# Two-layer decoder on eight cores: the query rows' decays multiplied by GpSimd a group ahead, and cross attention's context fetched during the recurrence

## The chip, the cores and the metric

One Trainium2 chip, all 8 of its cores, each with 2 of the 16 samples (128 tokens of 256 numbers each). The cores share nothing. The metric is the device time of the slowest core in microseconds (us).

## What is computed

Two decoder layers in float32, each of self attention, cross attention and a feed-forward part, all with a layer norm ahead and a residual sum behind. What matters here is the first layer's self attention, a gated recurrence over 16 heads of 128 x 128 states, and the cross attention behind it:

```python
def step(S, xs):
    q_t, k_t, v_t, a_t, b_t = xs
    Sk = jnp.einsum('bhvk,bhk->bhv', S, k_t)
    S = a_t[..., None] * S - (b_t[..., None] * (Sk - v_t))[..., None] * k_t[:, :, None, :]
    o_t = jnp.einsum('bhvk,bhk->bhv', S, q_t)
    return (S, o_t)
...
x = x + _L0_attn_ref(_layernorm(x, axis=-1), ...)
x = x + _L0_xattn_ref(_layernorm(x, axis=-1), ctx_2048, mask_Bx1x2048_fk1, mask_Bx1x2048_fk1, ...)
```

The decay a_t is a vector over the value index, one for each row of the state.

## The kernel before

Each engine has its program written out by hand, one block of code per engine and stage, with counting semaphores (`Count`: `rise` on an instruction, `wait` on an engine) as the only order between them. A new stage begins behind a barrier of all engines (`nc.Block()`).

`layer0_attention` (L186) first projects the 16 heads, then runs the recurrence. A lane is a sample and head, 32 on a core; a value index is a partition. The 128 tokens go in 32 groups of N = 4; four groups are a chunk of 16 tokens, eight a block of 32. `n` is the group, `x` its place in the block, `m` the chunk, `k` the block. The states are never formed: for each group the values `u` that it adds are solved from products of keys with keys (`KIND_K`) and of queries with keys (`KIND_Q`), and the decays between tokens.

Group by group, VectorE does this (loop at the end of its program):

- `base` (L610, L613): takes what TensorE weighed for the older tokens, times a decay, from the group's values. It waits for TensorE (`weighed`, or `far_psum` at a block's start);
- `solve` (L621, L624): three steps within the group, in PSUM (`un`, 4 tokens x 32 lanes);
- `age` (L636): `un` times the decay up to the group's end, `u_aged`, for which TensorE (turn, L1243) and GpSimd wait;
- `lift_queries` and `reduce_later` (L647 to L665): products that depend on the place in the block;
- `query` (L701, L704, L706): the products of the queries with the group's values. L701 spreads `un` over three target tokens, each with the decays between (`aged_u`, 3 x 96 elements per partition); L704 makes the group's last token; L706 multiplies the rows of queries, `rows[..., KIND_Q]`, by `aged_u`. TensorE sums them (`sum_queries`, L1153) behind `q_multiplied`;
- `weigh_rows` (L585): the rows of keys of the next group times the same decays, for its `solve`;
- once per chunk, L713, the scaling by the norm.

`rows` holds four groups' products in turn, the same in every partition; SyncE fetches each by a broadcast DMA (L476) once the group four before is through with it. `between` holds the decays between tokens of a group, 3 rows x 96, made by GpSimd once per chunk (L785).

GpSimd goes through its own list per group: `age_older` (L854 to L864) behind `u_aged`; from block 1 on `lift_far_queries` (L897), for which TensorE's far product (`add_far`, L1153 on `a_dots`) waits, which stands ahead of `sum_queries` in TensorE's order; the next chunk's decays (L785, L793 to L821), its spread keys (L830, L835), and the gating (L890). At the places 1, 3 and 5 TensorE turns older slots (L1166) before a boundary, after place 2 it begins a half level's weighing, after places 0 and 4 it has the variance (L1290).

`dots`, 6144 numbers per partition, first holds far products; SyncE lays them out by `lay_far` (48 DMAs, L487) in groups 4 to 7, and then its start takes `packed_u`, `far_kq` and, at the end, the output weights `wo` (L499).

`layer0_cross` (L1381) follows: SyncE issues eight loads in `load_cross0` (mask, six small tensors, context), waits for all, then issues the scales and layer 1's weights. TensorE waits for all eight and makes keys (L1656) and values (L1660, L1661) from the context, which need no norm, then queries (L1665) from the normed rows. VectorE makes the norm (L112 to L126), two products of the mask (L1525, L1526), spreads the keys (L1478, twice) and masks the queries (L1483); the first scores (L1618) wait for the queries. The expansion waits for ScalarE's rows of masks (L1548).

Of the kernel before, what the change touches and what calls it, by code (L numbers as in the profile page):

```python
# [74 lines left out]
SEMAPHORES = 256  # L75

# [58 lines left out]

class Weights:


    def __init__(self, nc, stack, g):
# [11 lines left out]
        self.cross0 = tensors(("c0_mask_col", "head_rows8", "c0_bias_qk", "c0_w_qk", "c0_wv", "c0_bias_v"))  # L151
        self.cross0_mask = s.sb("c0_mask", [P, B, D])
        self.ctx = s.sb("ctx", [P, B, D])
# [3 lines left out]
        self.cross0_loaded, self.scales_loaded = s.sem("cross0_loaded"), s.sem("scales_loaded")  # L157
# [7 lines left out]

    def load_cross0(self, sp):
        sp.dma_start(self.cross0_mask[:], self.dram["c0_mask"].partition_broadcast(P)).then_inc(self.cross0_loaded, 16)
        self.load(sp, self.cross0, self.cross0_loaded)
        sp.dma_start(self.ctx[:, :, :], self.dram["ctx_2048"].rearrange("b t d -> t b d")).then_inc(self.cross0_loaded, 16)
        self.cross0_all = 16 * (len(self.cross0) + 2)  # L170
# [15 lines left out]
def layer0_attention(nc, g):  # L186
# [25 lines left out]
    with ExitStack() as st:  # L212
# [18 lines left out]
        dots = s.sb("dots", [P, LANES, 2, FAR])  # L231
# [25 lines left out]
        aged_u = flat(head[1], "p x b t -> p (x b t)", 9 * LANES).rearrange("p (r y) -> p r y", r=3)  # L257
# [36 lines left out]
        def counts(name, by=1):  # L294
# [25 lines left out]
        weighted, solving, u_aged, q_lifted, reduced, u_spread, q_multiplied = (counts(k) for k in (  # L320
            "weighted", "solving", "u_aged", "q_lifted", "reduced", "u_spread", "q_multiplied"))
# [117 lines left out]

        def wait_far_laid(eng):  # L440

            for k in range(1, BLOCKS):
                far_laid[k].wait(eng, 2 * k * PACK)

        with nc.Block() as block:

            @block.sync
            def _(sp):
# [58 lines left out]
            def _(dve):  # L507
# [69 lines left out]
                def weigh_rows(n):  # L577

                    m, x = divmod(n, PER_CHUNK)
                    if n < MADE:  # L580
                        rows_made.wait(dve, n + 1)
                    else:
                        rows_loaded[n % DEPTH].wait(dve, n // DEPTH + (n % DEPTH >= MADE))
# [171 lines left out]
            def _(pool):  # L755
# [156 lines left out]
                for n in range(GROUPS):  # L912
# [1500 lines left out]
```

## Time and profile before

| what | us |
|---|---|
| runs shown: median (lowest to highest of 3) | 759.14 (738.25 to 759.38) |
| profiled execution, its own time | 735.7 |
| span of its slowest core (core 3) | 733.8 |
| spans of the eight cores | 726.8 to 733.8 |
| busy on core 3: PE / DVE / ACT / POOL | 611.7 / 404.4 / 279.3 / 212.4 |

The profile is one execution. PE is TensorE, DVE VectorE, ACT ScalarE, POOL GpSimd, SP SyncE; an `Lnnn` is a line of the kernel. A group's row ends with the idle time ahead of its instructions and what ended it. `bank` is PSUM; `a_head`, `a_beta`, `a_wbuf`, `a_acc` and `a_past` are rooms of the projection that the recurrence uses again (`a_head` for the query products and weighed keys, `a_dots` for far keys and queries). PEclk 1.00 is TensorE's upper level, 2.4 GHz, 0.50 its lower, 1.2 GHz.

### The profile page before, as it was taken

To read this page: it belongs to the slowest core of one execution; us is meant where nothing else is said; L and a number is where in the kernel's file an instruction comes from. 1 tells how busy PE (TensorE), PEld (TensorE's weight loads), DVE (VectorE), ACT (ScalarE), POOL (GpSimd) and SP (SyncE) were. 2 spreads that over 40 slices of the span, in tenths; PEclk is the share of its full clock that TensorE was granted. 3 is DMA by queue.
4 is the path that set the end of the run, shared out by engine and by line. 5 is a ranking of instruction groups with operands and counts; after the bars stand their busy time and mean duration, and the time that the engine had idled before them with its cause. 6 is when DMAs were issued, how large, how long until landed. Compare 5 with 4: busy or idle time off the path is not lost. (4 is left out here: it accounts for less than half of the span.)

```text
span 733.8 us, 10810 instructions; the slowest of 8 cores (726.8 to 733.8 us)
## 1 busy us (share of the span) xinstructions
PE 611.7 (83%) x3708; PEld 435.5 (59%) x3708; DVE 404.4 (55%) x1272; ACT 279.3 (38%) x790; POOL 212.4 (29%) x343
## 2 busy tenths in 40 slices
PE   2999998777888878987668979699787896299997
PEld 1777775545646646755455545588545553277775
DVE  3686666578787798679323575311364673332222
ACT  1665564514613723533305566311061662111110
POOL 0133445855676597252010660000101000000000
PEclk9999998698577798578695798799868999599999
DMA  5334441656212212123019700492000000000000
GB/s 119 112 116 148 130 150 45 136 88 145 88 57 87 87 59 87 58 82 119 1 40 138 201 1 2 188 335 80 1 1 1 1 2 9 19 0 1 1 0 15
DMA packets 29072, 54.06 MB, mean 74 GB/s; under 512 B 17973, under 2 KB 19895, under 8 KB 27960
## 3 DMA queue, kind: packets, MB, share of 16 engines
q1 hardware_dynamic: 29018, 53.37, 25.5%
q8 instruction: 30, 0.49, 0.3%
q14 instruction: 24, 0.20, 0.1%
HBM read 50.47 MB, written 1.44 MB: 71 GB/s over the span
## 5 line engine op out<-in xcount | busy, mean ns | idle before, releaser
L534 DVE SCALAR_TENSOR_TENSOR a_acc<-bank,a_scalars,a_acc 128x254 f32<-128x254 f32 (+2 forms) x144 | 59.2, 471 | 30.9 <-ACT a_acc L955 30.6
L1117 PE MATMUL bank<-a_xnT,a_wbuf 128*128 128x256 f32 x320 | 74.1, 388 | 0.0
L1117 PEld LDWEIGHTS bank<-a_xnT,a_wbuf 128*128 128x128 f32 x320 | 61.7, 195 | 9.7 <-issue 1.5
L1153 PEld LDWEIGHTS bank<-a_head,a_beta 128*128 128x128 f32 x256 | 43.6, 250 | 5.3 <-DVE a_head L706 4.0
L2123 DVE TENSOR_TENSOR e_hidden<-e_gated,bank 128x256 f32<-128x256 f32 x28 | 11.8, 421 | 63.3 <-PE bank L2184 63.3
L1153 PE MATMUL bank<-a_head,a_beta 128*128 128x128 f32 (+3 forms) x256 | 42.7, 324 | 1.6 <-DVE a_head L706 1.6
L2139 ACT ACTIVATE e_gated<-bank 128x256 f32<-128x256 f32 x28 | 10.8, 384 | 73.6 <-PE bank L2176 71.4
L769 POOL TENSOR_TENSOR a_head<-a_head,a_beta 128x256 f32<-128x256 f32 x16 | 12.9, 807 | 78.1 <-ACT a_head L973 78.1
L2190 PE MATMUL bank<-g_moe_down,e_hidden 128*128 128x256 f32 x112 | 31.4, 404 | 0.5 <-DVE e_hidden L2123 0.5
L1192 PE MATMUL bank<-a_spread_near,a_xn 64*128 64x128 f32 (+1 forms) x128 | 26.5, 508 | 5.9 <-ACT a_xn L1014 5.0
L2176 PE MATMUL bank<-e_xnT,w_moe_gate 128*128 128x256 f32 x112 | 30.7, 398 | 0.0
L2176 PE MATMUL bank<-e_xnT,w_moe_up 128*128 128x256 f32 x112 | 29.7, 389 | 0.0
L1875 ACT ACTIVATE c_probs<-c_probs,c_low 128x128 f32<-128x128 f32 x64 | 24.8, 389 | 8.8 <-DVE c_low L1794 8.7
L2118 DVE TENSOR_TENSOR m_hidden<-m_gated,bank 128x256 f32<-128x256 f32 x16 | 6.7, 421 | 38.1 <-ACT m_gated L2139 38.1
L1243 PE MATMUL bank<-g_ident,a_aged 128*128 128x128 f32 x28 | 10.2, 365 | 20.9 <-DVE a_aged L636 16.5
L1192 PE MATMUL bank<-g_moe_down,a_xn 64*128 64x512 f32 x64 | 23.1, 837 | 4.7 <-ACT a_xn L1019 3.3
L2176 PEld LDWEIGHTS bank<-e_xnT,w_moe_gate 128*128 128x128 f32 x112 | 22.2, 200 | 3.2
L624 DVE TENSOR_TENSOR bank<-bank,a_beta 128x96 f32<-128x96 f32 (+2 forms) x96 | 22.3, 232 | 3.3
L955 ACT ACTIVATE a_acc<-bank,a_scalars 128x256 f32<-128x256 f32 x32 | 16.3, 560 | 20.5 <-PE bank L1117 20.4
L2176 PEld LDWEIGHTS bank<-e_xnT,w_moe_up 128*128 128x128 f32 x112 | 22.1, 197 | 3.3
L621 DVE TENSOR_TENSOR a_beta<-a_head,bank 128x96 f32<-128x96 f32 (+2 forms) x96 | 21.1, 220 | 5.2
L1618 PE MATMUL bank<-c_k_spread,c_qT 32*128 32x512 f32 x64 | 22.5, 793 | 1.1 <-DVE c_qT L1483 1.1
(319 smaller groups left out, 1475.4 us busy)
## 6 DMA issues: line engine op xcount, KB each, us to landing
a_rows<-near_groups SPq DMA_DIRECT2D x30, 512.0 KB, 3.8
a_wbuf<-in_a_w SPq DMA_DIRECT2D x16, 640.0 KB, 5.1
w_moe_gate<-in_e_wg SPq DMA_DIRECT2D x1, 3584.0 KB, 12.7
w_moe_up<-in_e_wu SPq DMA_DIRECT2D x1, 3584.0 KB, 23.1
g_moe_down<-in_e_wd SPq DMA_DIRECT2D x1, 3584.0 KB, 33.1
a_far_dots<-in_m_codes SPq DMA_DIRECT2D x8, 384.0 KB, 5.9
w_moe_gate<-in_m_scales SPq DMA_DIRECT2D x24, 128.0 KB, 9.2
a_dots<-in_a_wo SPq DMA_DIRECT2D x1, 2048.0 KB, 7.5
```

Source lines behind the costliest of these rows:

```text
L534: conv_step.rise(dve.scalar_tensor_tensor(acc[p][:, c, :, late:], bank[:, :, 0:T - late], scalar(h, 4 * c + j), acc[p][:, c, :, late:], AL ...
L621: solving.rise(dve.tensor_tensor(step_prod[:, i:], wn[:, i:, i * LANES:(i + 1) * LANES], bcast(un[:, i, :], 1, N - 1 - i), ALU.mult))
L624: solving.rise(dve.tensor_tensor(un[:, i + 1:], un[:, i + 1:], step_prod[:, i:], ALU.subtract))
L769: kb_done.rise(pool.tensor_tensor(head[p][:, KB, :, 0:T], head[p][:, K_, :, 0:T], beta[p][:, :, :], ALU.mult))
L955: ins = act.activation(acc[p][:, c], half(0, c), ACT.Identity, bias=scalar(h, 12 + c), scale=scalar(h, 4 * c + 3))
L1117: ins = pe.matmul(o, w[:, c, i * P:(i + 1) * P], xnT[:, c, :], start=(c == 0), stop=(c == KT - 1))
L1153: return pe.matmul(o, centring, rhs, start=first, stop=last)
L1192: ins = pe.matmul(o, u_turned[half, slot], rhs, start=first, stop=last)
L1618: ins = pe.matmul(p_scores[u % 2][a][:, :], qT[rows, n, tt * P:(tt + 1) * P], k_spread[rows, n, first:first + 2, :], start=True, stop=True)
L1875: ins = act.activation(probs[:, step % 3, i], probs[:, step % 3, i], ACT.Exp, bias=low[:, step % 3, i:i + 1], scale=-1.0, accum_out=sums[: ...
L2176: ins = pe.matmul(p_gu[t % 3][:, o:o + N_TOK], w[:, c, t * P:(t + 1) * P], xnT[:, c, :], start=(c == 0), stop=(c == KT - 1))
L2190: ins = pe.matmul(p_acc[b][:, 0:D], hidden[:, t % 3, b * T:(b + 1) * T], wd[:, t, :], start=(t == 0), stop=(t == tiles - 1))
```

## The change

`query` loses L701. Instead GpSimd multiplies the query rows of group n + 1, in place, by the decays between, in a new `weigh_queries`, behind `age_older(n)` and ahead of the far lift; VectorE's last product takes the weighed rows and `un` itself, spread by a stride of zero, from PSUM. `wait_rows` is the old wait in a function of its own.

The room `dots` becomes part of a section `early` that outlives the attention (`EARLY_ROOM` is the same 6144 numbers). Mask and context go to its end once the far blocks are laid, behind the last rows and ahead of `wo`; the six small tensors go below them, behind the last far sum. `layer0_cross` no longer loads them; its `k_spread` and `probsT` lie in the same room.

```diff
+        self.mask, self.ctx = (self.room[:, end - i * B * D:end - (i - 1) * B * D].rearrange("p (b d) -> p b d", b=B) for i in (1, 2))
...
+    def load_context(self, sp):
+        sp.dma_start(self.mask, self.dram["c0_mask"].partition_broadcast(P)).then_inc(self.loaded, 16)
+        sp.dma_start(self.ctx, self.dram["ctx_2048"].rearrange("b t d -> t b d")).then_inc(self.loaded, 16)
+
+    def load_tensors(self, sp):
+        for name, tensor in self.tensors.items():
+            sp.dma_start(tensor, self.dram[name]).then_inc(self.loaded, 16)
...
-        dots = s.sb("dots", [P, LANES, 2, FAR])
+        dots = early.room[:, :].rearrange("p (l c j) -> p l c j", l=LANES, c=2)
...
+                wait_far_laid(sp)
+                early.load_context(sp)
                 far_psum.wait(sp, BLOCKS - 1)
                 far_out.wait(sp, 2 * (BLOCKS - 1))
                 reduced.wait(sp, reduced_before(PER_BLOCK * (BLOCKS - 1) + 6))
                 wo_loaded.rise(sp.dma_start(wo, g.dram["a0_wo"]))
+                far_added.wait(sp, PER_BLOCK * (BLOCKS - 1))
+                early.load_tensors(sp)
...
-                    u_spread.rise(dve.tensor_tensor(aged_u, between[m % 2][:, x, 0:3, 0:3 * LANES], bcast(un[:, 0:3 * LANES], 1, 3), ALU.mult))
                     u_aged.wait(dve, n + 1)
                     last = (z[:, 3].rearrange("p (x l) -> p x l", l=LANES) for z in (q_prod[n % 2], queries))
                     q_multiplied.rise(dve.tensor_tensor(*(wide(z) for z in last), aged_of(n), ALU.mult))
-                    u_spread.wait(dve, n + 1)
-                    q_multiplied.rise(dve.tensor_tensor(q_prod[n % 2][:, 0:3, 0:3 * LANES], queries[:, 0:3, 0:3 * LANES], aged_u, ALU.mult))
+                    q_weighed.wait(dve, n + 1)
+                    q_multiplied.rise(dve.tensor_tensor(q_prod[n % 2][:, 0:3, 0:3 * LANES], queries[:, 0:3, 0:3 * LANES],
+                                                        bcast(un[:, 0:3 * LANES], 1, 3), ALU.mult))
...
+                def weigh_queries(n):
+
+                    m, x = divmod(n, PER_CHUNK)
+                    wait_rows(pool, n)
+                    between_step.wait(pool, 3 * (m + 1))
+                    mine = rows[:, n % DEPTH, 0:3, KIND_Q, 0:3 * LANES]
+                    q_weighed.rise(pool.tensor_tensor(mine, mine, between[m % 2][:, x, 0:3, 0:3 * LANES], ALU.mult))
...
                     age_older(n)
+                    if n + 1 < GROUPS:
+                        weigh_queries(n + 1)
                     if k:
                         for i in FAR_SLICES[x]:
                             lift_far_queries(k, i)
...
-                w.load_cross0(sp)
                 sp.wait_ge(w.cross0_loaded, w.cross0_all)
```

GpSimd's list from the gating of block 0's last group (L890) through the first group of block 1 stands so before (L854 ages, L897 lifts the far queries):

```order
L890 TENSOR_TENSOR a_vb<-a_vb,a_gate 128x32x16
L854 TENSOR_TENSOR a_xnT<-a_aged,a_wbuf 128x128
L897 TENSOR_TENSOR a_dots<-a_dots,a_acc 128x4x32
L793 COPY a_wbuf<-a_decay 128x4x32
L796 TENSOR_TENSOR a_wbuf<-a_wbuf,a_decay 128x4x32 x3
```

and so now:

```order
L919 TENSOR_TENSOR a_rows<-a_rows,a_between 128x3x96
L931 TENSOR_TENSOR a_vb<-a_vb,a_gate 128x32x16
L887 TENSOR_TENSOR a_xnT<-a_aged,a_wbuf 128x128
L919 TENSOR_TENSOR a_rows<-a_rows,a_between 128x3x96
L938 TENSOR_TENSOR early_room<-early_room,a_acc 128x4x32
L826 COPY a_wbuf<-a_decay 128x4x32
L829 TENSOR_TENSOR a_wbuf<-a_wbuf,a_decay 128x4x32 x3
```

The new product (L919) stands ahead of the gating and, in the group behind it, between the ageing (L887) and the far lift (L938).

VectorE in the last group of block 0, from the ageing (L636) on, before:

```order
L636 TENSOR_TENSOR a_past<-bank,a_between 128x4x32
L739 COPY a_dots<-bank 128x512
L701 TENSOR_TENSOR a_head<-a_between,bank 128x288
L704 TENSOR_TENSOR a_head<-a_rows,a_past 128x128
L706 TENSOR_TENSOR a_head<-a_rows,a_head 128x3x96
L585 TENSOR_TENSOR a_head<-a_rows,a_between 128x288
L610 TENSOR_TENSOR bank<-bank,a_wbuf 128x128
```

and now:

```order
L669 TENSOR_TENSOR a_past<-bank,a_between 128x4x32
L772 COPY early_room<-bank 128x512
L736 TENSOR_TENSOR a_head<-a_rows,a_past 128x128
L738 TENSOR_TENSOR a_head<-a_rows,bank 128x3x96
L618 TENSOR_TENSOR a_head<-a_rows,a_between 128x288
L643 TENSOR_TENSOR bank<-bank,a_wbuf 128x128
```

L701 is gone, and the last query product (L738, before L706) reads `bank`, PSUM.

SyncE behind the last rows (L476), before:

```order
L499 DMA a_dots<-in_a_wo 128x4096
L445 UNCONDITIONAL_BRANCH
L1448 UNCONDITIONAL_BRANCH
L1450 ISA
L167 DMA w_c_mask<-in_c_mask 128x512
L164 DMA w_c_mask_col<-in_c_mask_col 128x4
L164 DMA w_head_rows<-in_head_rows 128x4
L164 DMA w_c_bias_qk<-in_c_bias_qk 128x2
L164 DMA w_c_w_qk<-in_c_w_qk 128x256
L164 DMA w_c_wv<-in_c_wv 128x128
L164 DMA w_c_bias_v<-in_c_bias_v 1x128
L169 DMA w_ctx<-in_ctx 128x2x256
```

and now:

```order
L161 DMA early_room<-in_c_mask 128x512
L162 DMA early_room<-in_ctx 128x2x256
L533 DMA early_room<-in_a_wo 128x4096
L166 DMA early_room<-in_c_mask_col 128x4
L166 DMA early_room<-in_head_rows 128x4
L166 DMA early_room<-in_c_bias_qk 128x2
L166 DMA early_room<-in_c_w_qk 128x256
L166 DMA early_room<-in_c_wv 128x128
L166 DMA early_room<-in_c_bias_v 1x128
L477 UNCONDITIONAL_BRANCH
L1492 UNCONDITIONAL_BRANCH
L1494 ISA
```

The eight loads move from behind the barriers of the next stage to both sides of `wo`.

## Rows read from the trace of the kernel before

**Rows 1.** Stage windows, core 3: stretch, its us, busy us of PE, PEld, DVE, ACT, POOL, PEclk, DMA share, GB/s

```profile
136.70:352.60 215.90, 179.55 (x1092) 123.52 (x1092) 171.28 (x495) 86.85 (x178) 126.72 (x215) 0.75 0.31 90
...
378.40:384.70 6.30, 0.00 (x1) 0.00 (x1) 2.94 (x9) 0.02 (x1) 2.90 (x2) 0.80 0.42 115
384.70:395.30 10.60, 9.57 (x24) 6.52 (x25) 2.75 (x6) 6.38 (x16) 0.00 (x0) 0.50 0.99 136
```

**Rows 2.** Waits of VectorE from 136.7 to 352.6 us: total us, times, longest

```profile
DVE bank L610 <- PE bank L1192: 16.1, 10, 2.6
...
DVE bank L610 <- PE bank L1209: 3.3, 2, 1.9
```

**Rows 3.** Timeline where cross attention begins: start us, us, engine, line, operation [idle before <-releaser]

```profile
378.61 0.34 SPq L167 DMA_DIRECT2D w_c_mask<-in_c_mask  x1
...
381.44 0.73 DVE L126 TENSOR_SCALAR c_xn<-g_x,c_norm_mean_var,c_norm_rstd 128x256 f32<-128x256 f32 x2 [0.81 <-POOL c_norm_rstd L121]
381.78 0.40 SPq L169 DMA_DIRECT2D w_ctx<-in_ctx  x1
...
384.68 0.17 DVE L1525 TENSOR_SCALAR c_mask_big<-w_c_mask_col 128x4 f32<-128x4 f32 x1 [2.51 <-DMA w_ctx<-in_ctx]
...
384.70 2.08 PE L1656 MATMUL bank<-w_ctx,w_c_w_qk 128*128 128x256 f32 x4 [7.07 <-DMA w_ctx<-in_ctx]
384.76 0.42 DVE L1526 TENSOR_SCALAR c_mask_scale<-w_c_mask 128x512 f32<-128x512 f32 x1
...
392.19 2.08 PE L1665 MATMUL bank<-c_xn,w_c_w_qk 128*128 128x256 f32 x4
...
392.40 1.28 DVE L1478 SCALAR_TENSOR_TENSOR c_k_spread<-bank,w_c_bias_qk,w_moe_up 128x1024 f32<-128x1024 f32 x1 [7.22 <-PE bank L1661]
...
394.31 0.88 DVE L1483 SCALAR_TENSOR_TENSOR c_qT<-bank,w_c_bias_qk,c_mask_scale 128x256 f32<-128x256 f32 x2 [0.62 <-PE bank L1665]
...
395.33 1.22 PE L1618 MATMUL bank<-c_k_spread,c_qT 32*128 32x512 f32 x2 [1.06 <-DVE c_qT L1483]
```

**Rows 4.** VectorE groups of the recurrence, shapes apart: busy us, mean ns | idle before

```profile
L706 DVE TENSOR_TENSOR a_head<-a_rows,a_head 128x288 f32<-128x288 f32 x32 | 20.5, 641 | 0.0
L585 DVE TENSOR_TENSOR a_head<-a_rows,a_between 128x288 f32<-128x288 f32 x31 | 19.0, 614 | 0.0
L701 DVE TENSOR_TENSOR a_head<-a_between,bank 128x288 f32<-128x288 f32 x32 | 14.1, 442 | 0.0
L704 DVE TENSOR_TENSOR a_head<-a_rows,a_aged 128x128 f32<-128x128 f32 x29 | 12.1, 418 | 0.0
```

**Rows 5.** Timeline at 232.5 us, VectorE and GpSimd

```profile
232.65 1.44 DVE L706 TENSOR_TENSOR a_head<-a_rows,a_head 128x288 f32<-128x288 f32 x1
232.53 1.24 POOL L785 TENSOR_TENSOR a_between<-a_between,a_decay 128x384 f32<-128x384 f32 x1
```

**Rows 6.** GpSimd groups nearest to the new product; then the line L857 (min/median/max ns)

```profile
L785 POOL TENSOR_TENSOR a_between<-a_between,a_decay 128x384 f32<-128x384 f32 x7 | 8.5, 1212 | 0.0
...
L857 POOL TENSOR_TENSOR a_xnT<-a_aged,a_wbuf 128x256 f32<-128x256 f32 x4 | 3.3, 836 | 6.2 <-PE bank L1166 5.7 <-DVE a_aged L636 0.5
L857 POOL TENSOR_TENSOR a_xnT<-a_aged,a_wbuf x4: 723/871/879, 141.4 to 311.6; 128x256 f32<-128x256 f32 x4
```

**Rows 7.** Timeline of the first group of block 1 (group 8)

```profile
187.57 0.91 POOL L854 TENSOR_TENSOR a_xnT<-a_aged,a_wbuf 128x128 f32<-128x128 f32 x1 [6.86 <-DVE a_aged L636]
...
188.44 1.04 POOL L897 TENSOR_TENSOR a_dots<-a_dots,a_acc 128x128 f32<-128x128 f32 x1
...
189.63 0.77 PE L1153 MATMUL bank<-a_dots,a_beta 128*128 128x128 f32 x2 [0.36 <-POOL a_dots L897]
189.63 0.65 DVE L706 TENSOR_TENSOR a_head<-a_rows,a_head 128x288 f32<-128x288 f32 x1
...
190.34 1.14 PEld L1153 LDWEIGHTS bank<-a_head,a_beta 128*128 128x128 f32 x5 [0.24 <-DVE a_head L706]
```

**Rows 8.** Stage window over the output projection's second half, columns as in rows 1

```profile
366.00:382.00 16.00, 11.63 (x54) 9.88 (x53) 3.59 (x10) 0.00 (x0) 2.93 (x2) 1.00 0.08 23
```

More of the change, by code:

```diff
@@ L75 @@
 SEMAPHORES = 256
+EARLY_ROOM = 2 * (T - 32) * B * 16
 class Section:
@@ L133, in bcast, with __init__ @@
     return ap.unsqueeze(axis).broadcast_to(shape[:axis] + [count] + shape[axis:])
+class EarlyWeights:
+    NAMES = ("c0_mask_col", "head_rows8", "c0_bias_qk", "c0_w_qk", "c0_wv", "c0_bias_v")
+    def __init__(self, nc, stack, g):
+        s = Section(nc, stack, "early")
+        self.dram = g.dram
+        self.room = s.sb("room", [P, EARLY_ROOM])
+        self.loaded = s.sem("loaded")
+        self.all = 16 * (len(self.NAMES) + 2)
+        end = EARLY_ROOM
+        self.mask, self.ctx = (self.room[:, end - i * B * D:end - (i - 1) * B * D].rearrange("p (b d) -> p b d", b=B) for i in (1, 2))
+        end -= 2 * B * D
+        self.tensors = {}
+        for name in self.NAMES:
+            shape = list(g.dram[name].shape)
+            size = int(np.prod(shape[1:]))
+            view = self.room[0:shape[0], end - size:end]
+            self.tensors[name] = view if len(shape) == 2 else view.rearrange("p (a b) -> p a b", a=shape[1])
+            end -= size
+        self.lowest = end
+    def load_context(self, sp):
[4 more added lines that the diff above has]
+            sp.dma_start(tensor, self.dram[name]).then_inc(self.loaded, 16)
 class Weights:
-    def __init__(self, nc, stack, g):
+    def __init__(self, nc, stack, g, early):
         s = self.section = Section(nc, stack, "w")
@@ L149, in tensors @@
             return {name: s.sb(name, list(d[name].shape)) for name in names}
-        self.cross0 = tensors(("c0_mask_col", "head_rows8", "c0_bias_qk", "c0_w_qk", "c0_wv", "c0_bias_v"))
-        self.cross0_mask = s.sb("c0_mask", [P, B, D])
-        self.ctx = s.sb("ctx", [P, B, D])
+        self.cross0, self.cross0_mask, self.ctx = early.tensors, early.mask, early.ctx
+        self.cross0_loaded, self.cross0_all, self.room = early.loaded, early.all, early.room[:, 0:early.lowest]
         self.attn1 = tensors(("a1_wq", "a1_wk", "a1_wv", "a1_wo", "a1_bias_qk", "a1_bias_vo", "cos_sin", "head_rows16"))
@@ L183, in load_moe, with layer0_attention @@
         self.moe_all = 16 * 4
-def layer0_attention(nc, g):
+def layer0_attention(nc, g, early):
     H, HD = 16, P
@@ L438, in reduced_before, with wait_rows @@
             return count
+        def wait_rows(eng, n):
+            if n < MADE:
+                rows_made.wait(eng, n + 1)
+            else:
+                rows_loaded[n % DEPTH].wait(eng, n // DEPTH + (n % DEPTH >= MADE))
         def wait_far_laid(eng):
@@ L579, in weigh_rows @@
                     m, x = divmod(n, PER_CHUNK)
[L580 to L583, printed above, removed]
+                    wait_rows(dve, n)
                     between_step.wait(dve, 3 * (m + 1))
```

22 lines of the change are left out of this document (9 added, 13 removed).

## The prediction

> **What bounds the kernel now.** I read the stage windows first, then the VectorE waits and groups of the recurrence, then the timeline where cross attention begins. The recurrence lasts from 136.7 to 352.6 us, 215.9 us of the 733.8 us span; in it VectorE is busy 171.28 us, TensorE 179.55 us by modelled ends at a mean granted clock of 0.75, and GpSimd 126.72 us [rows 1]. No engine fills it: it is a chain of 32 groups that goes from VectorE (solve, age) to TensorE (turn, weigh) and back. Where VectorE waits at a group's first operation (L610), it is for TensorE's weighing or far sums: 10 times for 16.1 us and 2 times for 3.3 us [rows 2]. In the other 19 of 31 passages VectorE comes straight from L585, so its own work is last. These are mostly the groups at even places of a block of eight; at the odd places TensorE has the longer lists.
>
> Behind the recurrence and the output projection comes cross attention. Its eight loads are issued from 378.61 to 382.2 us, TensorE starts on the context at 384.70 us, and the first scores come at 395.33 us [rows 3]. From 378.4 to 384.7 TensorE does nothing, and from 384.7 to 395.3 it is busy 9.57 of 10.6 us at a granted clock of 0.50, its lower level, 1.2 GHz [rows 1]. This is on the path: everything up to the end follows it.
>
> **The change, part by part.**
>
> *VectorE loses L701.* Thirty-two times 442 ns, 14.1 us in all [rows 4], of which some 0.36 us a time is progress, since the next operation starts before it has ended.
>
> *The final product, L706, takes its third operand from PSUM instead of SBUF.* L706 has its two inputs in SBUF and takes 641 ns in the mean, L701 with one in PSUM and the same 288 elements takes 442 ns [rows 4]. The difference is GpSimd's: at 232.65 us L706 starts 0.12 us behind a GpSimd product of 384 elements, which ends at 233.77 us, and L706 ends 0.32 us behind that, 1.44 us in all [rows 5]. So a VectorE operation with both inputs in SBUF waits for the running GpSimd operation; with an input in PSUM it doesn't. I take the new product as 0.44 us, 0.20 us less a group. With L701 gone, a group whose last link is VectorE gains up to 0.36 + 0.20 = 0.56 us.
>
> *GpSimd gets a product of 3 x 96 elements per group.* Not in the trace. The nearest rows are 723 ns as the least for 256 elements (mean 836) and 1212 ns for 384 [rows 6]; between them 288 elements take some 0.85 us, and that is my value, with 0.72 and 1.2 as ends. GpSimd has 215.9 - 126.7 = 89 us to spare in the recurrence, and 32 x 0.85 = 27 us fit in. But the product has two prices. First, L704 and L585 keep both inputs in SBUF, and a group's new product stands just where they run: each may wait for it, 0.2 to 0.85 us, instead of for what stood there before. I set 0.25 us a group against the 0.56 and keep about 0.3. Second, what stands behind it on GpSimd comes 0.85 us later. I went through that queue group by group. The chunk's decays, the spread keys and the gating have slack. One row has none: at the first group of blocks 1 to 3, GpSimd's lift of the far queries (L897) ends at 189.48 us, TensorE's far product waits for it until 189.63 us and takes 0.77 us, and the sum over queries behind it in TensorE's order begins at 190.34 us, after 0.24 us of waiting for L706 [rows 7]: the two ends meet there. With the new product ahead of L897 the far product begins some 0.9 us later, and TensorE's list there (sums, variance, older slots, weighing) is what the next group waits for. That costs 3 x 0.9 = 2.7 us, and nothing of what VectorE saves in those groups arrives.
>
> *The sum for the recurrence.* Of the 19 passages, 4 stand ahead of a group (the fourth of each block) that waits for TensorE's half-level weighing, which goes back to the group before; what is saved there turns into waiting. Three are the first groups just priced. Two more stand where TensorE was done only just before, and I give them nothing. Ten keep 0.33 us, 3.3 us. Net 3.3 - 2.7 = 0.6 us less. The ends: all 19 keep 0.64 us (the 442 ns and the 0.20 us), 12 us less; or every passage has 0.85 - 0.64 = 0.2 us too much and the three pay 0.9 us, 9 us more.
>
> The Trainium skill, GPSIMD Engine Reference, section "Engine selection", speaks against this part: two-input elementwise work belongs on VectorE, about 2x faster there. The rows agree on the ratio (0.85 against 0.44 us). By that page's 4497 ns for 2048 elements, 288 would be an estimate of 0.63 us and a fixed part; the sum would be some 2 us better by it.
>
> *The rows of decays and the rows of keys.* GpSimd now waits for each group's broadcast rows about a group earlier than VectorE did. They are issued three groups ahead and land in 3.8 us in the median, so nothing; after group 5, when the issue queue is full of far blocks, it may cost part of a us once.
>
> *The context fetched early.* Mask and context go out behind the last rows, ahead of the output weights, and the six small tensors behind the last far sum, some 3 us of issuing in a queue with nothing to do there until the projection. All land before 378.4 us. TensorE can then begin at 378.5 instead of 384.7 us, 6.2 us sooner. What follows is a chain with three ends. VectorE: the normed rows end at 381.44 + 0.73 = 382.2 us, then 0.17 us and 0.42 us for the two mask products, so the key expansion (L1478) may start at 382.9 us; it takes 1.28 us and the two masked queries 0.88 us more, 385.1 us; scores at 385.2 us [rows 3]. TensorE: keys and values took from 384.70 to 392.2 us at the lower level, 7.5 us. Between 366 and 382 us the clock was at its upper level [rows 8], and now the projections follow the output projection with a gap of about 1 us instead of 7. At that level they take about half, 3.8 us: done at 382.3 us, ahead of VectorE. So the scores come 395.33 - 385.2 = 10.1 us sooner. Had the clock fallen, keys and values would end at 386.0 us and the gain would be 6.2 us. All loads behind them (scales, layer 1) are issued 6 us sooner too, the stage keeps its length, and nothing to the end starts on anything but this.
>
> The Trainium skill, TensorE: Matmul & The Clock Gate, section "What's actually happening", says the lower level is the default and activity lifts it; by that the projections right behind a busy stretch run at 2.4 GHz. The row from 384.7 to 395.3 us doesn't fit it neatly: busy at 0.50 throughout [rows 1]. By the page the sum stays, by this row's doubt it is 3.9 us worse: that is a rival below.
>
> **Sum.** Against the profiled execution's own 735.7 us (span 733.8 us): 735.7 - 10.1 - 0.6 = 725.0 us. The three runs shown lie higher, 738.25 to 759.38 us with a median of 759.14 us, 23.4 us above the profiled one; the same offset on the forecast would give 748 us, and the upper end of the range allows for that.
>
> **Rivals.**
>
> A. *VectorE's whole saving arrives.* For it: 19 of 31 passages without a wait [rows 2], and 1.44 us stalls of L706 that vanish [rows 5]. Against: TensorE's lists at the odd places, and L897. 19 x 0.64 = 12.2 us: 735.7 - 10.1 - 12.2 = 713.4 us.
>
> B. *The clock falls at the start of cross attention all the same.* For it: 10.6 us of busy TensorE at 0.50 before [rows 1]. 735.7 - 6.2 - 0.6 = 728.9 us.
>
> C. *GpSimd becomes the link, and the kernel is slower.* Place: between the ageing of a group and L704, L585 and L897. Price: the new product with what it blocks goes onto the path of every passage, 31 x 0.85 = 26.4 us; less 10.1 us: 752.0 us. It decides from 10.1 / 31 = 0.33 us a group upwards. For it: L704 or L585 is blocked wherever a GpSimd operation runs. Against: GpSimd is idle 41% of the stage, and L704 and L585 are blocked before the change too. The skill's rule above would point here.
>
> D. *The early context does little, since the norm is what ends last.* TensorE waits for the normed rows anyway and scores begin only 384.70 - 382.2 = 2.5 us sooner. 735.7 - 2.5 - 0.6 = 732.6 us. Against: keys and values, 7.5 us, don't need the norm.
>
> **How the numbers follow.** Forecast 0.50, A 0.14, B 0.25, C 0.06, D 0.05. Range 713 to 750 us: the lower end is A, the upper takes in B, D, the 9 us end of the recurrence and the offset of the median. Two per cent (about what a measurement of this kernel can tell from no change) are 14.7 us. Faster by more needs under 721.0 us: A and a quarter of the forecast's own spread, 0.27. Slower by more needs C at its full price, 0.04. Within: 0.69.
>
> **What would show it.** Right: the first scores some 10 us sooner after the attention block's end, with TensorE at clock 1.00 in the projections; the final query product at 0.44 us throughout; the new GpSimd product near 0.85 us; L704 and L585 longer than 418 and 614 ns in the mean; TensorE's far product waiting for GpSimd 0.9 us more at three groups; a recurrence within 4 us of 215.9. Wrong: a recurrence over 10 us shorter or longer, scores less than 7 us sooner, or the time saved there given back before the MLP.

## The result, and the profile after

| | before | changed |
|---|---|---|
| first measurement, median of 6 runs each | 759.26 us (738.25 to 785.34) | 757.74 us (755.36 to 761.2) |
| first measurement, ratio | | 1.022, 95% interval 1.012 to 1.032 |
| later, beside run e5, median of 15 and 10 runs | 740.48 us | 735.18 us |
| later, ratio | | 0.994, 95% interval 0.992 to 0.996 |

The forecast was 725.0 us, range 713 to 750 us. The kernel moved much less than forecast: it gains 0.6% where its cores run undisturbed. The first measurement's 757.7 us lies above the range. In all six of its runs some of the cores had a mean clock of 0.82 or less, and the profiled execution (759.0 us) shows what that is: part of the program at a granted clock of 0.81, a third level beside 0.50 and 1.00, which later runs of the same kernel mostly lack. The first ratio, 1.022, sets such runs against the two shortest of before (738.25 and 745.57 us), so it does not measure the change. The later ratios and mean spans leave out the executions that this level lengthens, of the kernel before as of the others.

The spans and mean clocks of six of the changed kernel's cores:

```profile
core 0: 727.7 us, clock 0.850
core 1: 730.4 us, clock 0.846
core 2: 746.0 us, clock 0.817
core 3: 746.9 us, clock 0.810
core 4: 750.9 us, clock 0.810
core 5: 757.2 us, clock 0.806
```

Stage windows of the changed kernel in the MLP, first core 3, then core 1 (columns as in rows 1):

```profile
570.00:620.00 50.00, 48.65 (x291) 27.86 (x292) 28.91 (x152) 28.30 (x133) 0.00 (x0) 0.81 0.00 1
```

```profile
570.00:620.00 50.00, 43.09 (x308) 24.75 (x306) 28.61 (x152) 27.86 (x133) 0.00 (x0) 0.98 0.01 4
```

Core 3 gets through 291 matmuls where core 1 gets through 308. The level shows on cores 2 to 5 only, and from 482 us on, so in the MLP and behind. The stages ahead are therefore compared over all eight cores, the rest also over the four that never show it (0, 1, 6, 7), and all again with e5, where no core does. Means in us; each stage runs from one row of the timeline to another (the first aging product, L636 before and L669 after; the end of the last output projection; the first and the last scores matmul; the first MLP matmul):

| stage | before | changed | changed, e5 |
|---|---|---|---|
| first aging to end of output projection | 243.5 | 247.1 | 246.1 |
| from there to the first scores | 17.8 | 7.6 | 7.7 |
| first to last scores | 59.9 | 65.6 | 65.4 |
| last scores to MLP | 14.6 | 14.6 | 14.6 |
| MLP to end | 260.5 | 269.9 (261.2 on cores 0, 1, 6, 7) | 261.3 |
| span | 731.2 | 740.2 (730.2 on those) | 730.2 |

Ten us are gained ahead of the first scores, over five are lost right behind them, and the first stage, with the recurrence, is 2.6 to 3.6 us longer. The column of before is one execution with a mean span of 731.2 us; beside the later runs the mean span of before is 732.9 to 735.2 us. So differences of one to four us against this column can be the execution's own.

**The start of cross attention** went as forecast. Timeline of the changed kernel, core 0 (answers to rows 3; `early_room` holds the context and its weights):

```profile
378.86 1.10 PE L1699 MATMUL bank<-early_room 128*128 128x256 f32 x4 [0.79 <-PEq L477]
...
383.02 1.62 PE L1708 MATMUL bank<-c_xn,early_room 128*128 128x256 f32 x4
385.71 2.07 PE L1661 MATMUL bank<-early_room,c_qT 32*128 32x512 f32 x4 [1.06 <-DVE c_qT L1526]
```

The four context matmuls take 1.10 us instead of 2.08, so the clock is still at its upper level, and what the first scores wait for is VectorE's masked query, as the prediction's chain had it.

**Inside cross attention** the time is given back at one instruction. The same core, VectorE, then GpSimd:

```profile
419.60 0.34 DVE L1550 RECIPROCAL c_recip<-c_sums 128x32 f32<-128x32 f32 x1
419.98 9.02 DVE L1553 TENSOR_SCALAR c_recip_wide<-c_recip,early_room 128x128 f32<-128x128 f32 x2
428.92 0.41 DVE L1536 CUSTOM_DVE_ANT_0 w_moe_up<-bank,w_moe_up 128x256 f32<-128x256 f32 x1
```

```profile
412.71 8.05 POOL L1512 TENSOR_TENSOR mlp_up<-g_moe_down,w_moe_gate 128x1024 f32<-128x1024 fp8e4 x4
420.71 8.01 POOL L1512 TENSOR_TENSOR mlp_down<-g_moe_down,w_moe_gate 128x1024 f32<-128x1024 fp8e4 x4
```

VectorE's first widening of the reciprocals (both operands in SBUF) starts at 419.98 us and ends with GpSimd's last unpacking product, 428.7 us: 8.83 us for the first of its two instructions. Free, each takes 0.28 us. The kernel before meets the tail of the same products, core 0 again:

```profile
429.40 2.92 DVE L1510 TENSOR_SCALAR c_recip_wide<-c_recip,w_c_mask_col 128x128 f32<-128x128 f32 x2
```

There the unpacking stood from 15.2 to 39.0 us after the first scores and the widening at 36 us; now it stands from 19.0 to 43.0 us. The scores came 10 us sooner, but the scales that the unpacking waits for (24 loads behind the tensors) are issued only 6 us sooner. The Trainium skill, SBUF — State Buffer, section "Who interferes with whom", has a rule for this: GpSimd and a VectorE operation in a two-port mode share one port pair, the one that issues first has it for its whole instruction, and the other blocks fully. The trace agrees that VectorE stands still, and differs in the price: it waits not for one GpSimd instruction of 2.0 us but through the rest of one and four more. No row tells which mode the widening runs in.

**The recurrence.** Windows, waits and groups of the changed kernel, core 0 (answers to rows 1, 2, 4 and 6):

```profile
134.50:349.20 214.70, 171.91 (x1090) 117.26 (x1090) 155.89 (x460) 86.85 (x178) 149.28 (x246) 0.77 0.34 93
```

```profile
DVE bank L643 <- PE bank L1236: 25.6, 12, 4.3
...
DVE a_head L738 <- POOL a_rows L919: 1.2, 1, 1.2
```

```profile
L618 DVE TENSOR_TENSOR a_head<-a_rows,a_between 128x288 f32<-128x288 f32 x31 | 17.3, 559 | 0.2 <-DMA a_rows<-near_groups 0.2
L736 DVE TENSOR_TENSOR a_head<-a_rows,a_aged 128x128 f32<-128x128 f32 x28 | 16.1, 575 | 0.0
L738 DVE TENSOR_TENSOR a_head<-a_rows,bank 128x288 f32<-128x288 f32 x31 | 13.7, 443 | 1.2 <-POOL a_rows L919 1.2
...
L919 POOL TENSOR_TENSOR a_rows<-a_rows,a_between 128x288 f32<-128x288 f32 x32 | 28.2, 880 | 8.7 <-DVE a_aged L669 7.4 <-DMA a_rows<-near_groups 1.3
```

The new product takes 0.88 us, VectorE's last one 0.44 us, both as priced. VectorE is busy 155.89 us instead of 171.28, and what it waits for TensorE's weighing has grown from 16.1 to 25.6 us: VectorE's saving has become waiting. (Rows 1 and 2 are of core 3 and these of core 0. Core by core, from the first to the last aging, the busy time is 169.3 to 171.7 us before and 154.2 to 156.1 us now, the wait 11.1 to 16.6 us before and 25.6 to 32.3 us now.)

### The profile page after: what moved, and what is told of

Same layout as the page of the kernel before. It is cut to its first block and busy times, and to the rows that moved or that the text cites. A ratio compares the mean times of both kernels' runs of the same rounds, so it can differ in the third digit from the quotient of the medians.

```text
span 757.2 us, 10838 instructions; the slowest of 8 cores (727.7 to 757.2 us)
## 1 busy us (share of the span) xinstructions
PE 635.1 (84%) x3708; PEld 447.5 (59%) x3708; DVE 391.9 (52%) x1240; ACT 280.0 (37%) x790; POOL 236.8 (31%) x375
## 5 line engine op out<-in xcount | busy, mean ns | idle before, releaser
L570 DVE SCALAR_TENSOR_TENSOR a_acc<-bank,a_scalars,a_acc 128x254 f32<-128x254 f32 (+2 forms) x144 | 59.2, 471 | 30.9 <-ACT a_acc L999 30.6
L1197 PEld LDWEIGHTS bank<-a_head,a_beta 128*128 128x128 f32 x256 | 45.5, 259 | 2.8 <-DVE a_head L738 1.6
L2182 ACT ACTIVATE e_gated<-bank 128x256 f32<-128x256 f32 x28 | 10.8, 384 | 73.7 <-PE bank L2219 71.5
L919 POOL TENSOR_TENSOR a_rows<-a_rows,a_between 128x288 f32<-128x288 f32 x32 | 28.2, 882 | 8.8 <-DVE a_aged L669 7.4
L643 DVE TENSOR_TENSOR bank<-bank,a_wbuf 128x128 f32<-128x128 f32 x31 | 9.1, 292 | 35.1 <-PE bank L1236 32.3
L1837 DVE CUSTOM_DVE_ANT_0 c_probs<-bank,c_mask 128x128 f32<-128x128 f32 x64 | 14.8, 287 | 18.8 <-PE bank L1960 18.7
L1661 PE MATMUL bank<-early_room,c_qT 32*128 32x512 f32 x64 | 23.6, 829 | 1.1 <-DVE c_qT L1526 1.1
```

The lines of the kernel that those rows point to most:

```text
L570: conv_step.rise(dve.scalar_tensor_tensor(acc[p][:, c, :, late:], bank[:, :, 0:T - late], scalar(h, 4 * c + j), acc[p][:, c, :, late:], AL ...
L919: q_weighed.rise(pool.tensor_tensor(mine, mine, between[m % 2][:, x, 0:3, 0:3 * LANES], ALU.mult))
L1197: return pe.matmul(o, centring, rhs, start=first, stop=last)
L1661: ins = pe.matmul(p_scores[u % 2][a][:, :], qT[rows, n, tt * P:(tt + 1) * P], k_spread[rows, n, first:first + 2, :], start=True, stop=True)
L1837: ins = dve.tensor_tensor_reduce(probs[:, u % 3, i], p_scores[u % 2][i // 2][:, i % 2 * T:(i % 2 + 1) * T], m, -scale, 3.0e38, ALU.add, AL ...
```

## The experiments

Mean spans are over the eight cores and over the runs; that says more than the slowest core alone. Before it is 735.2 us beside e1 to e4, 732.9 beside e5 to e8, and 734.4 beside e9 to e12 (9 to 19 runs each; every group of four shared one chip, and the three chips differ). What is said of stages comes from one profiled execution of each kernel, eight cores.

**e1 and e2: each part alone.** e1 is the change with VectorE's product back (L701 and L706 of before, no `weigh_queries`). e2 is the kernel before with

```
-   u_spread.rise(dve.tensor_tensor(aged_u, between[...], bcast(un[...]), ALU.mult))
+   q_weighed.wait(dve, n + 1)                       # and weigh_queries(n + 1) on GpSimd
```

> The change with the query weighing put back on VectorE as in the kernel before; only the early context stays. Three stages are read: the recurrence (first aging product to the end of the last output projection; 243.5 us before, 247.1 after, mean of the cores), the gap from there to the first scores (17.7 and 7.6 us) and the scores' span of cross attention (first to last scores matmul: 58.4 to 61.7 and 65.2 to 65.9 us). My theory: the recurrence's +3.6 us comes from the weighing on GpSimd, so here it is 243.5 +- 1; the gap is 7.6; the scores' span is 65 to 66 as in the change, since what lengthens it hangs on the early start. End: about 4 to 5 us under the kernel before on cores with equal clock. Rival: the early context's transfers disturb the recurrence; then it is about 247 here too, and the end equals the change's.

> The kernel before with the query weighing on GpSimd alone; the context is fetched as before. My theory: the recurrence is 247 +- 1 us long (243.5 before), the gap to the first scores 17.7 and the scores' span 58.4 to 61.7 as before; the end is 3 to 4 us later than before on cores with equal clock. Rival (the weighing is free and the transfers of the context cost the recurrence): recurrence 243 us, end as before or 0.6 us earlier.

e1: 737.27 us, ratio 0.993 (0.991 to 0.996), mean span 730.3 us; gap 7.4, scores 66.6 us. e2: 742.24 us, ratio 1.0005 (0.996 to 1.005), mean span 736.1 us; gap 17.9, scores 59.8 us. So the longer scores' span hangs on the early context, as the theory said, and the gain is -4.9 us where 10.1 were forecast. The recurrence answers less clearly: 246.2 us in e2 as the theory said, but 245.9 us in e1, nearer to the rival's 247 than to 243.5. One profile's mean over eight cores varies too much for this; below, profiles are pooled.

**e3: is it the collision?** GpSimd waits for the widening before it unpacks the down weights:

```
 for out, values, k, cols in mlp_weights(g):
     by = scales[:, k, cols]
     if k == 2:
+        pool.wait_ge(widened, 1)
```

> The change, and GpSimd waits for VectorE's first widening of the reciprocals before it unpacks the down weights of the MLP (four products of 2.0 us). My theory: the first widening took 9.0 us because those products hold VectorE off; here its two instructions take under 1 us, the scores' span falls from 65 - 66 to 57 - 59 us, and the MLP begins 6 to 8 us earlier against the last output projection (87.9 us in the change, so 80 to 82); the products end some 1 us later than in the change and delay nothing. Rival: the span is long because TensorE's clock is 1.2 GHz for more of it, or since the transposes' evictions are late; then the widening gets short and the span stays above 63 us.

728.0 us, ratio 0.979 (0.975 to 0.983). The scores' span is 54.5 us (65.6), the MLP begins 76.7 us after the output projection (87.7 to 87.9), and the rest is as in the change. The tile of the reciprocals in e3, core 0 (least, median, longest ns, its two widenings together):

```profile
L1554 DVE TENSOR_SCALAR c_recip_wide<-c_recip,early_room x4: 274/283/794, 425.2 to 451.4; 128x128 f32<-128x128 f32 x4
```

One wait gives back all that cross attention had lost and 5 us more; the span ends below the 57 to 59 us expected. The first widening had taken 7.3 to 9.7 us of the 11, and the clock has a part too. Windows from 42 us after the first scores on, core 0 of the changed kernel, then of e3 (columns as in rows 1):

```profile
427.90:441.50 13.60, 8.40 (x40) 5.71 (x42) 7.67 (x31) 7.05 (x26) 0.82 (x1) 0.50 0.01 2
```

```profile
433.50:447.10 13.60, 13.36 (x121) 8.71 (x122) 9.95 (x43) 10.70 (x38) 0.89 (x1) 1.00 0.01 2
```

On all eight cores of the changed kernel TensorE's clock falls to 0.50 here, for 13.6 us or a little more; in the kernel before for 6.8 us (10.3 on core 3), in e3 not at all within the scores' span. So the clock as a cause apart from the collision is out: with the collision its fall is gone too. On some cores the first widening still meets the tail of the up weights (up to 1.8 us).

**e4: does the far lift's delay cost?** The call of `weigh_queries(n + 1)` stands behind `lift_far_queries`:

```
 age_older(n)
-if n + 1 < GROUPS:
-    weigh_queries(n + 1)
 if k:
     for i in FAR_SLICES[x]:
         lift_far_queries(k, i)
+if n + 1 < GROUPS:
+    weigh_queries(n + 1)
```

> The change, with GpSimd's weighing of the next group's query rows put behind the lift of the far queries instead of ahead of it. In the change the lift of the far queries starts 0.9 to 1.3 us later at the first place of a block than before. My theory: this delay is worth about 3 x 0.9 us in all, so the recurrence is 247.1 - 2.7 = 244.4 us; the weighing itself is then later, but still ahead of the product that reads it. Rival: the delay hides, and the recurrence loses at the odd places, where TensorE and the evictions set the pace, whatever stands on GpSimd: 246.5 to 247.5 us.

734.99 us, ratio 0.989 (0.984 to 0.994), mean span 724.5 us; recurrence 242.8 us, below the 244.4 us of the theory. TensorE's far product at the first group of the last block, in the changed kernel (core 0) and in e4 (core 0):

```profile
305.66 0.77 PE L1197 MATMUL bank<-early_room,a_beta 128*128 128x128 f32 x2 [1.61 <-POOL early_room L938]
```

```profile
311.39 0.77 PE L1197 MATMUL bank<-early_room,a_beta 128*128 128x128 f32 x2 [0.36 <-POOL early_room L938]
```

The wait for the lift is 1.61 us with the weighing ahead of it and 0.36 us without, as before. The four odd-numbered cores have a recurrence of 237.7 to 240.1 us and the four others 246.9 to 247.8: between these two sets the granted clock differs, not the code (85 to 87 us at 0.50 up to the last aging on the first, 116 to 119 us on the second). The second set lies where the rival put it, the first far under the theory, so the stage alone does not decide; the single passages, further down, do.

**e5 to e8: the change again, both edits, and controls.** e5 is the changed kernel, e6 has the edits of e3 and e4, e7 is e1 with e3's edit, e8 the kernel before with e3's edit.

> The changed kernel itself, word for word, beside more runs of the kernel before on one chip. From the runs of its parts on the second chip (mean span of the cores before 735.1 us, context alone 730.3, weighing alone 736.1) my theory gives the change -4.8 + 1.0 = -3.8 us: mean span 731 +- 1.5, time 737 to 740 us, ratio to before 0.993 to 0.998. The 757.7 us of the first chip then hold some 20 us of the lower clock at the end of the program, which hit some cores in all its six runs, and which is no property of the change. Rival: the change draws the lower clock by itself (it runs the scores while GpSimd unpacks), and shows spans of 745 us and more in most of its runs here too; ratio above 1.01.

> The change with both edits: GpSimd's weighing behind the lift of the far queries, and the unpacking of the down weights held until the first widening. My theory: they add up, -6.4 us (weighing behind the lift) and -10.2 us (held unpacking) against the change: mean span of the cores 714 +- 2, time 718 to 723 us, ratio to before 0.967 to 0.975. Rival: the shorter recurrence of the kernel with the weighing behind the lift is luck of the clock in its few runs; then the span is that of the held unpacking alone, 720 us, ratio 0.979.

> The context early and the held unpacking, with the weighing on VectorE as before. My theory: -10.7 us against the context alone (730.3): mean span 719.6 +- 1.5, time 724 to 729 us. Together with the run before it this says what the weighing on GpSimd is worth where its place is right: 4 to 7 us if theory and e4 hold. Rival: nothing, then both have the same span.

> The kernel before with the held unpacking alone. In its trace the first widening already meets the unpacking of the down weights (2.9 us on core 0, 5.6 us on core 3, where it takes under 1 us free). My theory: it gives 2 to 5 us here, mean span 731.5 +- 1.5, ratio 0.993 to 0.998, and its scores' span falls from 58 - 62 to 55 - 57 us. Rival: as much as with the early context (10 us), which would mean that the held unpacking works by something else than the collision.

| | median us | ratio to before (95%) | mean span us | scores' span us |
|---|---|---|---|---|
| e5 | 735.18 | 0.994 (0.992 to 0.996) | 730.5 | 65.4 |
| e6 | 723.52 | 0.977 (0.974 to 0.980) | 714.0 | 54.6 |
| e7 | 728.65 | 0.985 (0.982 to 0.988) | 721.6 | 57.7 |
| e8 | 733.74 | 0.992 (0.989 to 0.995) | 727.1 | 54.1 |

e5: the change does not by itself bring the clock of 0.81 (spans of 728.0 to 731.9 us in its profile, and 8 of 10 runs without it; before, 14 of 15). e6: the mean span as forecast, 714; the median and the ratio fall just outside their ranges, since the slowest core counts and cores still differ by 11 us. e7 missed its span by 2 us: on five of eight cores the unpacking starts later and the first widening still loses 3.3 to 4.8 us to the up weights. Between e7 and e6 lie 7.6 us of mean span, but the weighing on GpSimd, in its right place, is not shown to be worth all of them: in the profiles 4.2 us of it are in the stage of the recurrence, and 3.1 us in the scores' span, where e7 has that loss and e6 mostly not. e8: the kernel before had the collision too, and gains 5.8 us, a little over the 2 to 5 expected and far from the rival's 10.

**e9 to e12: the start, the limit, and one hold more.** All contain e6. e9 moves the first weighing ahead of the first chunk's preparation; e10 leaves out the multiplication of the query rows by the decays altogether; e11 holds GpSimd before its seventh unpacking product (`if i == 6`) instead of its ninth; e12 is e9 and e11.

```
+weigh_queries(0)
 spread(0)
 prepare_after(0)
 prepare_chunk(0)
-weigh_queries(0)
```

> The kernel of e6 (both edits) with GpSimd's very first weighing moved ahead of the spread and the products that prepare the first chunk. In every kernel with the weighing on GpSimd, VectorE waits 1.1 us for it in the first passage (5.5 us instead of 4.6), and TensorE's clock rises to 2.4 GHz 20.5 us after the first aging on all cores, not after 10 to 17 us as where VectorE weighs; the fourth passage (places counted from 0: place 3) is then 9.6 us instead of 8.5. My theory: the first passage is 4.6 again and the clock rises earlier on some cores, so that place 3 is near 8.5: recurrence 1 to 2 us shorter than e6's 241.7, mean span 712 to 713. Rival: the first passage gets shorter, but the clock still rises after 20.5 us (it depends on what TensorE gets to do later), and place 3 stays at 9.6: at most 0.9 us in all.

> The kernel of e6 without any multiplication of the query rows by the decays (it leaves this part of the computation out), so neither VectorE nor GpSimd pays for it: the most that taking the product off VectorE can bring. My theory: VectorE's saving of about 0.4 us a group is given back wherever the pair of passages ends with TensorE's chain (odd places), so even this kernel shortens the first-to-last aging only to 209 - 212 us, from 215 to 217.5 us with the product on VectorE and 209.6 to 218.3 us in e6. Rival: GpSimd's own time for the product is what takes the saving back; then this kernel falls well under 209 us, to about 203.

> The kernel of e6 with GpSimd's hold already before its seventh unpacking product, not its ninth. In e3 and e7 the first widening still met the last up products: 0.3 to 4.8 us, the more the later the scales had landed. My theory: the two widening instructions take 0.3 us each on all cores, the scores' span is 53 to 55 us on all cores, 0.5 to 1 us under e6's mean of 54.6; the unpacking ends some 4 us later (49 us after the first scores) and delays nothing, since the MLP starts at 77 us. Rival: the span doesn't change, since e6 has 53.4 to 55.0 on seven cores already and the rest is the clock.

> All four edits: the change, the weighing behind the lift, the first weighing early, and the hold before the seventh product. My theory: mean span 712 +- 2, time 718 to 722 us, ratio to before 0.970 to 0.976. Rival: e6 is the best there is, 723.5 us and 0.977.

| | median us | ratio to before (95%) | mean span us | first to last aging us | scores' span us |
|---|---|---|---|---|---|
| e9 | 720.07 | 0.971 (0.967 to 0.976) | 713.4 | 211.0 | 55.2 |
| e10 | 722.39 | 0.972 (0.965 to 0.978) | 712.0 | 206.0 | 56.2 |
| e11 | 728.23 | 0.981 (0.975 to 0.986) | 718.2 | 212.9 | 58.7 |
| e12 | 721.84 | 0.972 (0.969 to 0.976) | 715.9 | 209.9 | 59.2 |

e9 has the lowest time, 3% under the kernel before; the intervals of e12 and e6 overlap its own. Its mean span, 713.4 us, lies just above the 712 to 713 expected. The changed kernel's first passage on VectorE, core 0, and e9's, core 3:

```profile
136.31 0.46 DVE L738 TENSOR_TENSOR a_head<-a_rows,bank 128x288 f32<-128x288 f32 x1 [1.17 <-POOL a_rows L919]
```

```profile
134.89 0.44 DVE L738 TENSOR_TENSOR a_head<-a_rows,bank 128x288 f32<-128x288 f32 x1
```

The wait is gone, the first passage takes 4.6 us again and the fourth 8.4 us (9.6), so the theory held against its rival: TensorE's clock, which rose 20.0 to 20.7 us after the first aging on every core of every kernel whose first weighing on GpSimd is late, rises after 10 to 17 us on all eight of e9's cores. Where VectorE weighs it does so on 29 of 32 cores, in e12 on six of eight; the others rise at 20 us. Place 3 follows the rise on every core: 8.0 to 8.2 us where the clock rises after 10 us, 8.3 to 8.6 after 17, 9.9 to 10.1 on those five.

e10 came out between the two theories (206.0 us; 209 to 212 and 203 were expected): giving back at the pairs is real but takes less than I thought. Against e9 and e12 (210.5 us) GpSimd's own product costs some 4.5 us in its best place, with a standard error of 1.2 us, and e10 also has 7.4 us less at clock 0.50.

e11 missed, and is the most useful miss. Every widening is now 0.3 us, yet the scores' span is 58.7 us instead of 54.6. Core 3 of e11, VectorE, then GpSimd:

```profile
422.94 0.41 DVE L1562 TENSOR_TENSOR c_y<-bank,c_recipT 128x256 f32<-128x256 f32 x1
423.39 3.22 DVE L1564 TENSOR_TENSOR g_x<-g_x,c_y 128x256 f32<-128x256 f32 x1
```

```profile
414.23 4.06 POOL L1514 TENSOR_TENSOR mlp_up<-g_moe_down,w_moe_gate 128x1024 f32<-128x1024 fp8e4 x2 [2.51 <-DVE c_recip_wide L1555]
418.25 8.08 POOL L1514 TENSOR_TENSOR mlp_down<-g_moe_down,w_moe_gate 128x1024 f32<-128x1024 fp8e4 x4
```

The later unpacking ends at 426.3 us, and now the first sample's addition (two SBUF inputs, 0.42 us when free) is the one that waits, 3.2 us. "Delays nothing", read off the MLP's start alone, was the same mistake as in the prediction. The scores' span loses more than the 3.2 us: some 5 us behind it TensorE's clock falls to 0.50 for 7 to 10 us. e12 loses to the same hold: 59.2 us of scores' span, and a mean span of 715.9 us, above its 712 +- 2.

## Why the prediction was wrong, point by point

*The context early, -10.1 us: the step itself was right.* The gap shrank by 10.2 us (17.8 to 7.6), at the upper clock, and VectorE's masked query was last. Rivals B and D are out.

*"The stage keeps its length, and nothing to the end starts on anything but this": this step failed.* The stage grew by 5.7 us, over half of what had been gained, a sign of being wrong that the prediction itself had named. The prediction itself had read from rows 5 that a VectorE operation with both inputs in SBUF waits for GpSimd, and used it for 0.2 us a group in the recurrence; it never asked which such operations stand in cross attention, where GpSimd runs twelve products of 2.0 us back to back, released by loads that move forward 6 us where the scores move 10. e3 shows it from one side (-11 us in the stage from one wait) and e8 from the other (the kernel before paid 5.8 us there already). What the early context brings is 4.9 us (e1), not 10.1.

*The recurrence, -0.6 us: wrong sign, 3.3 us off.* From the first to the last aging it is 215.3 us without and 218.0 us with the change. Term by term, means in us (passages counted from 0; the last row is the time of TensorE at clock 0.50 in this stretch):

| | before, e8 | context alone: e1, e7 | changed, e5, e3 | behind the lift: e4, e6, e11 | first early too: e9, e12 | no product: e10 |
|---|---|---|---|---|---|---|
| cores pooled | 16 | 16 | 24 | 24 | 16 | 8 |
| place 0 | 4.6 | 4.6 | 5.5 | 5.5 | 4.6 | 4.6 |
| place 3 | 8.4 | 8.6 | 9.6 | 9.6 | 8.4 | 8.3 |
| even places, 4 to 30 | 93.6 | 93.9 | 85.3 | 84.4 | 85.3 | 83.4 |
| odd places, 5 to 29 | 97.0 | 98.8 | 105.8 | 102.1 | 100.4 | 98.2 |
| of these 9, 17 and 25 | 20.2 | 20.4 | 22.8 | 20.2 | 19.6 | 20.4 |
| all 31 | 215.3 | 217.4 | 218.0 | 213.4 | 210.5 | 206.0 |
| clock 0.50 | 105.4 | 109.9 | 107.7 | 99.4 | 90.0 | 82.6 |

"Ten keep 0.33 us", 3.3 us: wrong in both its halves (and 0.56 - 0.25 is 0.31, not 0.33). The even places saved 8.3 us, 0.6 us each, all of the 0.56 us set for L701 and the unblocked product: nothing of the 0.25 us set for new blocking shows in their length. In the operations a part of it does: over all cores L736 takes 574 ns where L704 took 408, while L618, for which a longer time was forecast as well, takes 544 ns where L585 took 649. But the odd places, whose length I took as fixed by TensorE, don't keep it: TensorE's list runs across both passages, so what VectorE saves in the even one it waits for in the odd one. Places 26 and 27 on core 0, before (the TensorE product, and VectorE's L610 that waits for it), and then changed:

```profile
324.59 1.13 PE L1192 MATMUL bank<-g_moe_down,a_xn 64*128 64x512 f32 x4 [0.35 <-ACT a_xn L1014]
```

```profile
325.76 0.30 DVE L610 TENSOR_TENSOR bank<-bank,a_wbuf 128x128 f32<-128x128 f32 x1 [0.26 <-PE bank L1192]
```

```profile
326.92 1.13 PE L1236 MATMUL bank<-g_moe_down,a_xn 64*128 64x512 f32 x4 [0.35 <-ACT a_xn L1058]
```

```profile
328.10 0.30 DVE L643 TENSOR_TENSOR bank<-bank,a_wbuf 128x128 f32<-128x128 f32 x1 [1.99 <-PE bank L1236]
```

Place 26 went from 7.7 to 6.0 us, place 27 from 6.0 to 8.1. Core 0 of before is an extreme; over the pooled cores place 26 goes from 7.0 to 6.0 us and place 27 from 7.1 to 8.1. From TensorE's turn of the aged values in place 26 (314.89 us before, 316.77 us changed) to the end of that product it is 10.8 and 11.3 us: the same list. Outside places 9, 17 and 25 the odd ones grew by 6.2 us.

The delay of L897, "3 x 0.9 = 2.7 us", was right: places 9, 17 and 25, where the late far product ends last, are 2.6 us longer, and are back at 20.2 us with the weighing behind the lift. This does not hang on the clock's path: place 25 is 7.35 us on 14 of 16 cores before, 8.2 us on all 24 changed, and behind the lift 7.45 us on 14 of 24 (the remaining cores have it at about 5.85 us both before and behind the lift). The other 2 us by which all 31 passages shrink there (218.0 to 213.4 us) go with 8.3 us less at clock 0.50, and are not shown to come from the lift. Two terms were missing, and e9 gets both back: VectorE's 1.1 us wait for the very first weighing (place 0, +0.9) and the later rise of TensorE's clock behind it (place 3, +1.2).

The prediction did not foretell either that the context alone makes this stretch 2.1 us longer (215.3 to 217.4 us, with a standard error of 0.9 us); only the rival of e1 had the transfers disturb the recurrence. Places 8, 12, 20, 24 and 28, whose length hardly varies between these cores, are the same to 0.01 us; the difference lies where the clock varies between cores. Whether the early loads have to do with it stays open.

*The offset of the median.* I allowed for 23 us between the profiled execution and the runs and ended the range at 750. Most likely the clock of 0.81 was in the runs shown of before too, though no row of the profile had it; it stayed with the changed kernel, and the range ended 8 us too low. With the offset the forecast itself stood at 748 us, so 750 left next to no room for a recurrence that doesn't get shorter. That is a miss of the range by itself; without it the forecast of -10.7 us is still twice the -5.3 us measured beside e5.

*Rivals A and C.* VectorE's whole saving did not arrive. GpSimd became the link directly at place 0, and through the far lift at places 9, 17 and 25; it is not the link of every passage. Rival C's 752.0 us also lay above the stated range, which ended at 750.

Left open: why TensorE's clock takes one path on some cores and another on others, with the same code (237.7 or 247 us for the same recurrence in e4). Over the 112 core traces used here, within a kernel each us more at 0.50 goes with 0.24 us more between first and last aging; what starts it was not tried.

## What to carry over

A transfer moved forward carries only its own reader forward. List every operation of every engine in the stage behind it with the thing that releases it: those that move (here the scores and VectorE's widening) will meet those that don't or that move less (here GpSimd's unpacking, released by other loads). Where GpSimd runs a row of long products, look for each VectorE operation that works from SBUF alone, and let GpSimd wait a moment ahead of it; check that the tail doesn't land on the next one. And where two engines take turns in being last, sum over the pair of passages, not over the passages in which the improved engine is last.

## What the hardware showed that was not expected

- A VectorE operation from SBUF alone can be held off by several GpSimd instructions in a row: 8.83 us, through the rest of one and four whole products of 2.0 us. On seven of eight cores of the kernel before the first widening got in between two products (it took 0.5 to 1.6 us) and the second waited for one (2.05 us); on core 3 of before (5.44 us) and on all cores of the change it waited to the end of the row.
- A third granted level, 0.81, beside 0.50 and 1.00, came and went by core: cores 2 to 5 of the changed kernel's profile have it, 0, 1, 6 and 7 don't. The Trainium skill, TensorE: Matmul & The Clock Gate, section "Seeing it yourself", tells of 13/16 of the clock for a whole die when three of its cores run dense matmuls. The level agrees (0.81); here two cores of a die had it while the other two stayed at 1.00. In all six runs of the first measurement the cores with a mean clock of 0.82 or less are whole pairs, of 0 and 1, 2 and 3, 4 and 5, 6 and 7.
- Small delays of VectorE go with more than themselves through TensorE's clock: the cores whose widening took 2.4 us or more in e6 and e9 (e6 core 7, e9 cores 4 and 6) have a second stretch of 6.8 us at 0.50, from 41 us after the first scores on, and a scores' span of 57.8 to 58.9 us; those where it took 0.5 to 2.1 us have no such stretch, and 53.1 to 54.5 us. This is no fixed limit: on core 0 of e7, at 2.0 us, the clock already falls for 3.4 us (56.4 us). What makes it fall was not tried.
